# Finer signals in the middle thread of an audio-tower kernel: half transposes, pairs of batches, high parts first

## The chip, the cores and the metric

One NeuronCore of a Trainium2 chip runs the whole kernel. The metric is the device time of one execution in microseconds. Before the change three runs gave a median of 885.82 us (882.95 to 889.16). TensorE is called PE here, VectorE DVE, ScalarE ACT, GpSimd POOL, as in the profile.

## The reference

The input x is 16 batches x 256 tokens x 192 channels, fp32. Five blocks follow one another:

```
h = windowed attention(x)                       # 256 -> 128 tokens per batch, 12 heads of 16, max over token pairs for q
h = h + LN(LN(h) + proj(kernel attention(LN(h))))   # 64 random features, exp(proj - |t|^2/2), kv products, normalised
h = h + MoE(LN(h))                              # router: mean over tokens, softmax, top 1 of 3 experts, 192-768-192, exact gelu
h = h + selective scan(LN(h))                   # delta = softplus(x Wd + b); state 16 per channel, scanned along the 128 tokens
h = h + LN(ffn(LN(h)))                          # 192-128-192, relu
```

`_layernorm` is (x - mean) / sqrt(var + 1e-5) over the 192 channels.

## The kernel before, in words

**Tiling.** The 16 batches are worked in four groups (g = 0 to 3) of four batches (GB = 4). A tile of a group has its 128 channels (or tokens) on the partitions and 4 x 128 = 512 columns. The 192 channels are held as 128 + 64; the last 64 are held twice (`xn[:, :, C:C+CR]` is a copy of `xn[:, :, P:C]`, made by `duplicate`, L1318), so that a transposed second half fills 128 rows too.

**Products.** Large products are made of fp16 pieces. `hi_parts` (ACT, L626 and L627) casts the transposed group from PSUM banks 3 and 4 to `x_h` and `x_d`; `lo_parts` (DVE, L1326 and L1330, for the router's group L1328) makes the remainders `x_l` and `x_e`. A product (`split_mm`, L833 to L837) is five matmuls with these pieces.

**Three threads.** Each engine's program is written out ahead by `program`: steps s = 0 to 5, and in step s the threads attention(s), middle(s-1) and scan(s-2) are cut into segments (a `yield` ends one) which are sorted by the times in `T_TIMES`, `M_TIMES` and `S_TIMES`. So each engine has one fixed order of instructions, in which segments of the three threads take turns, and an instruction that waits holds up whatever stands behind it, of whichever thread. There is no barrier between steps. The change leaves the three lists alone. Step 1 holds attention and middle, steps 2 and 3 all three threads, step 4 middle and scan, step 5 the last scan alone.

**The middle thread of a group**, in the order of its 34 segments:
- Layernorm 0. DVE takes moments (`bn_stats`, `bn_aggr`, L1304 and L1307), POOL makes `ln_ve` = var + eps (L455), `ln_nu` = -mean (L456), `ln_rs` = pow(ln_ve, -1/2) (L458), `ln_nm` = ln_nu x ln_rs (L460), ACT applies them batch by batch (`apply`, L682), DVE duplicates the last 64 channels, PE transposes (`to_channels`: four transposes to bank 3, L937, four to bank 4, L939, and one signal `gT` at the end), ACT and DVE make the parts.
- Queries and keys of the kernel attention: six tiles by `split_mm` into banks 5, 3, 4, 5, 3, 4; ACT squares one half (L695), DVE copies the other (L1430). Values (L699). Features of the queries (L1034, exp L705).
- For each batch b: key features (`features_k`, L1046, banks 3 and 4), exp (L712), key-value product (L1059, bank 5), masked copy (L1439). PE does the product of b and then the features of b+1.
- Numerators and denominators (L1070, 48 small matmuls; `p_num` signals after each 24). DVE adds the small constant (L1446), inverts (L1448), multiplies batch by batch (L1453) and duplicates (L1456), after both signals. Then transposes, parts, projection, residual (L1463).
- Layernorm 1: moments, POOL's four steps, ACT's `apply` to `xn`, DVE times gamma (L1470) and plus `h` (L1473), each one instruction over 768 columns. POOL has added beta to `h` before.
- Layernorm 2 (as 0), router on DVE (sums over tokens L1482 and L1483, logits L1093 and L1094 on PE, L1492 to L1503), experts (gelu L735 and L736, second product L1118 and L1120, residual L1513).
- Layernorm 3 (as 0). DVE copies both banks to `s_x` (L1522, L1523) and only then makes the low parts; PE makes the two products for delta; DVE scales them (`s_z`, L1528); ACT does Abs, Exp(-), Ln(1+) over both halves at once (L747, L749, L751, 1024 columns); DVE makes `s_dt` (L1533).

**The scan thread** of a group starts with `s_dt`: ACT exp (L759), ACT minus one (L768), POOL times `s_x` (`weigh`, L542), DVE with PE's product (L1545), DVE scan (L1554), DVE product (L1561), for 24 tiles. On POOL the layernorm 0 of the next group (segment M0) stands ahead of the first `weigh` (segment S0). In the last two groups PE adds up the products (L1185), in the others POOL (L535). The final feed-forward with its own two layernorms is the scan's tail.

## Time and profile before

| | us |
|---|---|
| median of three runs | 885.82 |
| the profiled execution | 886.64 |
| its span, first to last instruction | 884.9 |
| PE busy | 695.6 (79%) |
| DVE busy | 613.2 (69%) |
| ACT busy | 387.2 (44%) |
| POOL busy | 346.9 (39%) |

Busy PE counts matmuls whose ends are modelled. The mean granted PE clock is 0.898 of full speed; at full speed (2.4 GHz) a 512-column fp16 matmul follows the one before it by 0.215 us, at the lower level (1.2 GHz) by 0.43 us. The DMA engines move little after the first 200 us. In the rows of a timeline the first two numbers are start and duration in us; what stands in brackets at the end is the engine's idle time before the instruction, and who ended it.

### The profile page before, as it was taken

To read this page: it belongs to the slowest core of one execution; us is meant where nothing else is said; L and a number is where in the kernel's file an instruction comes from. 1 tells how busy PE (TensorE), PEld (TensorE's weight loads), DVE (VectorE), ACT (ScalarE), POOL (GpSimd) and SP (SyncE) were. 2 spreads that over 40 slices of the span, in tenths; PEclk is the share of its full clock that TensorE was granted. 3 is DMA by queue.
4 is the path that set the end of the run, shared out by engine and by line. 5 is a ranking of instruction groups with operands and counts; after the bars stand their busy time and mean duration, and the time that the engine had idled before them with its cause. 6 is when DMAs were issued, how large, how long until landed. Compare 5 with 4: busy or idle time off the path is not lost.

```text
span 884.9 us, 12920 instructions
## 1 busy us (share of the span) xinstructions
PE 695.6 (79%) x4626; PEld 480.0 (54%) x4626; DVE 613.2 (69%) x1070; ACT 387.2 (44%) x644; POOL 346.9 (39%) x432
## 2 busy tenths in 40 slices
PE   3876699577589997787689996887599978749974
PEld 1665459566345774476245763585256736615542
DVE  3477564755478679965697789956684596359983
ACT  3256463454546353425546433523654333255420
POOL 5023240321067657633357656612323241224531
PEclk9988699879789998999699998999799889979995
DMA  5132310200000000000000000000000000000000
GB/s 187 37 128 83 122 60 13 72 13 1 1 13 1 13 1 13 0 14 1 18 13 1 13 1 0 1 2 1 19 1 1 1 1 2 1 18 1 1 1 18
DMA packets 8877, 19.59 MB, mean 22 GB/s; under 512 B 1992, under 2 KB 4712, under 8 KB 8048
## 3 DMA queue, kind: packets, MB, share of 16 engines
q1 hardware_dynamic: 7088, 15.63, 5.0%
q10 hardware_dynamic: 1728, 3.15, 1.2%
q8 instruction: 39, 0.64, 0.3%
q14 instruction: 22, 0.18, 0.1%
HBM read 17.20 MB, written 1.57 MB: 21 GB/s over the span
## 4 chain that ended last, share of the span: by engine, by line
PE 48%; DVE 29%; issue 9%; ACT 7%; POOL 5%; DMA 1%; DVEq 0%; POOLq 0%; SPq 0%; ACTq 0%
DVE scan_arena L1554 6%; PE ps L833 5%; PE ps L837 4%; PE ps L836 4%; PE ps L835 4%; PE ps L834 4%; PE ps L1118 3%; PE ps L1070 3%; PE ps L903 3%; PE ps L1046 2%; DVE scan_arena L1545 2%; PE ps L1059 2%; PE ps L1034 2%; DVE scan_arena L1561 2%; POOL ln_rs L458 2%
## 5 line engine op out<-in xcount | busy, mean ns | idle before, releaser
L542 POOL TENSOR_TENSOR scan_arena<-scan_arena,s_x 128x512 f32<-128x512 f32 x96 | 127.3, 1326 | 164.7 <-ACT scan_arena L768 164.7
L833 PE MATMUL ps<-x_h,sw_h 128*128 128x512 f16 x200 | 82.5, 412 | 80.9 <-DVE scan_arena L1561 27.9
L759 ACT ACTIVATE scan_arena<-s_dt,a_all 128x512 f32<-128x512 f32 x96 | 68.4, 716 | 57.6 <-DVE scan_arena L1554 57.5
L1554 DVE TENSOR_TENSOR_SCAN scan_arena<-scan_arena 128x512 f32<-128x512 f32 x48 | 82.5, 1719 | 1.6
L836 PE MATMUL ps<-x_d,sw_d 128*128 128x512 f16 x200 | 82.3, 412 | 0.0
L837 PE MATMUL ps<-x_e,sw_d 128*128 128x512 f16 x200 | 82.1, 411 | 0.0
L835 PE MATMUL ps<-x_h,sw_l 128*128 128x512 f16 x200 | 82.0, 410 | 0.0
L834 PE MATMUL ps<-x_l,sw_h 128*128 128x512 f16 x200 | 81.9, 409 | 0.0
L833 PEld LDWEIGHTS ps<-x_h,sw_h 128*128 128x128 f16 x200 | 20.8, 104 | 110.8 <-DVE scan_arena L1561 35.4
L535 POOL TENSOR_TENSOR scan_arena<-scan_arena 128x512 f32<-128x512 f32 x44 | 68.1, 1547 | 9.7 <-DVE scan_arena L1561 9.7
L1561 DVE SCALAR_TENSOR_TENSOR scan_arena<-ps,scan_arena 128x512 f32<-128x512 f32 x96 | 65.8, 686 | 5.6 <-PE ps L837 3.7
L446 POOL TENSOR_TENSOR t_qm<-t_qa,headmask 128x1024 f32<-128x1024 f32 x16 | 30.4, 1901 | 86.3 <-DVE t_qa L1335 86.3
L768 ACT ACTIVATE scan_arena<-scan_arena 128x512 f32<-128x512 f32 x96 | 59.6, 625 | 1.3
L1554 DVE TENSOR_TENSOR_SCAN scan_arena<-scan_arena,ps 128x512 f32<-128x512 f32 x48 | 58.6, 1220 | 1.6
L632 ACT ACTIVATE t_p<-t_p 128x512 f32<-128x512 f32 x48 | 30.1, 626 | 54.2 <-DVE t_p L1370 54.0
L455 POOL TENSOR_SCALAR ln_ve<-ln_mv 128x4 f32<-128x4 f32 x16 | 3.7, 230 | 122.5 <-DVE ln_mv L1307 122.5
L1545 DVE SCALAR_TENSOR_TENSOR ps<-ps,ra_all,scan_arena 128x512 f32<-128x512 f32 x48 | 36.0, 750 | 12.2 <-PE ps L837 6.7
L1366 DVE TENSOR_REDUCE t_mx<-ps 128x4 f32<-128x512 f32 x48 | 32.6, 680 | 16.2 <-PE ps L903 15.9
L1351 DVE TENSOR_TENSOR t_p<-ps,t_p 128x512 f16<-128x512 f32 x48 | 32.5, 681 | 14.5 <-ACT t_p L642 14.4
L1545 DVE SCALAR_TENSOR_TENSOR scan_arena<-ps,ra_all,scan_arena 128x512 f32<-128x512 f32 x48 | 35.5, 739 | 7.7 <-POOL scan_arena L542 7.7
L1513 DVE SCALAR_TENSOR_TENSOR h<-ps,m_w,h 128x192 f32<-128x192 f32 x16 | 6.7, 418 | 44.8 <-PE ps L1120 44.8
L903 PE MATMUL ps<-t_ka,t_qm 128*128 128x128 f32 x256 | 37.5, 308 | 0.0
(279 smaller groups left out, 1876.6 us busy)
## 6 DMA issues: line engine op xcount, KB each, us to landing
scan_arena<-in_w_scan_dram SPq DMA_DIRECT2D x5, 1280.0 KB
x_raw<-in_x_t_dram ACTq DMA_DIRECT2D x12, 256.0 KB, 2.6
scan_arena<-in_w_exp_dram SPq DMA_DIRECT2D x3, 768.0 KB
w<-in_w_dram SPq DMA_DIRECT2D x1, 1728.0 KB
out_dram<-scan_arena SPq DMA_DIRECT2D x4, 384.0 KB, 2.6
scan_arena<-in_w_att_dram SPq DMA_DIRECT2D x1, 1152.0 KB
scan_arena<-in_w_att_dram SPq DMA_DIRECT2D x1, 576.0 KB
s_dt<-in_x_t_dram SPq DMA_DIRECT2D x2, 256.0 KB, 5.7
```

Source lines behind the costliest of these rows:

```text
L535: tt(s_acc[:, half, :], s_acc[:, half, :], s_h[:, k % NH, :], ALU.add).then_inc(s_sum.sem, 1)
L542: tt(s_w[:, i % NW, :], s_w[:, i % NW, :], s_x[:, i // N1, :], ALU.mult).then_inc(s_wxs.sem, 1)
L759: act(s_a[:, i % NA_, :], s_dt[:, i // N1, :], ACT.Exp, scale=a_all[:, i:i + 1]).then_inc(s_as.sem, 1)
L833: mm(o, a[0], b[0], start=True, stop=False)
L834: mm(o, a[0], b[1], start=False, stop=False)
L835: mm(o, a[1], b[0], start=False, stop=False)
L836: mm(o, a[2], b[2], start=False, stop=False)
L837: return mm(o, a[3], b[3], start=False, stop=True)
L903: last = mm(o, t_qm[:, w, 2 * j:2 * j + 2, :], t_ka[:, w, :], start=True, stop=True)
L1545: stt(out=scan_in(g, i), in0=o, scalar=ra_all[:, i:i + 1], in1=w, op0=ALU.mult, op1=ALU.mult).then_inc(s_bx.sem, 1)
L1554: e.tensor_tensor_scan(s_h[:, i % NH, :], s_a[:, i % NA_, :], scan_in(g, i), 0.0, ALU.mult, ALU.add).then_inc(s_hs.sem, 1)
L1561: stt(out=st, in0=bank(scan_bank(g, k, 1)), scalar=1.0 / WS, in1=st, op0=ALU.mult, op1=ALU.mult).then_inc(s_pr.sem, 1)
```

## The change

All of it is in the middle thread; the scan thread gets one more wait.
- `gT` signals twice per transposed group: after bank 3 (which needs no duplicate) and after bank 4. PE starts a batch's transposes when that batch is normalised. `hi_parts`, `lo_parts` and the router's sum over bank 3 wait for their own bank.
- `eps` and the negated mean go from POOL to DVE, behind the moments.
- In layernorm 1, ACT's `apply` is gone. DVE makes (y - mean) x gamma in four instructions behind the moments and, one segment earlier than before, times rstd plus `h` in four more; POOL makes the pow alone. The moments of layernorm 2 stay in their segment.
- The first three query/key tiles, and the first of the two delta products, do the three matmuls that need only high parts first and the two with low parts later; the first tile's `p_qk` comes after eleven matmuls.
- PE does the key features of b+1 ahead of the key-value product of b.
- The normalisation of the attention works by pairs of batches, each after its own `p_num`.
- The copies to `s_x` go from DVE to ACT, behind `hi_parts`; the `s_z` to `s_dt` chain works by halves.

The diff, without the lines that only give the signals their new counts:

```diff
@@ -451,12 +451,13 @@
...
-                wait(e, ln_aggr, g, GB * (k + 1))
-                e.tensor_scalar(ln_ve[:, :], ln_mv[:, :, 1], EPS, None, ALU.add).then_inc(ln_eps.sem, 1)
-                e.tensor_scalar(ln_nu[:, :], ln_mv[:, :, 0], -1.0, None, ALU.mult).then_inc(ln_eps.sem, 1)
-                wait(e, ln_eps, g, 2 * k + 2)
-                tt(ln_rs[:, :], ln_ve[:, :], minus_half[:, :], ALU.pow).then_inc(ln_pow.sem, 1)
-                wait(e, ln_pow, g, k + 1)
+                n = k - int(k > 1)
+                wait(e, ln_eps, g, k + 1)
+                tt(ln_rs[:, :], ln_ve[:, :], minus_half[:, :], ALU.pow).then_inc(ln_rstd.sem if k == 1 else ln_pow.sem, 1)
+                if k == 1:
+                    return
+                wait(e, ln_pow, g, n + 1)
+                wait(e, ln_neg, g, n + 1)
                 tt(ln_nm[:, :], ln_nu[:, :], ln_rs[:, :], ALU.mult).then_inc(ln_rstd.sem, 1)
@@ -622,8 +623,9 @@
...
                 q = g % 2
-                wait(e, gT, g, n + 1)
+                wait(e, gT, g, 2 * n + 1)
                 act(x_h[:, q, :], bank(3), ACT.Copy).then_inc(g_hi.sem, 1)
+                wait(e, gT, g, 2 * n + 2)
                 act(x_d[:, q, :], bank(4), ACT.Copy).then_inc(g_hi.sem, 1)
@@ -717,7 +719,6 @@
...
                 yield
-                apply(g, 1, p_y)
                 yield
@@ -740,18 +741,26 @@
...
                 hi_parts(g, 3)
-                yield
-                yield
-
-                wait(e, s_zs, g, 2)
-                act(s_u[:, :, :], s_z[:, :, :], ACT.Abs).then_inc(s_abs.sem, 1)
-                wait(e, s_abs, g, 1)
-                act(s_u[:, :, :], s_u[:, :, :], ACT.Exp, scale=-1.0).then_inc(s_exp.sem, 1)
-                wait(e, s_exp, g, 1)
-                act(s_u[:, :, :], s_u[:, :, :], ACT.Ln, bias=1.0).then_inc(s_ln.sem, 1)
+                again(e, s_wxs, g, NT)
+                act(s_x[:, 1, :], bank(4), ACT.Copy).then_inc(s_xc.sem, 1)
+                wait(e, g_lo, g, 7)
+                act(s_x[:, 0, :], bank(3), ACT.Copy).then_inc(s_xc.sem, 1)
+                yield
+                yield
+
+                for s in range(2):
+                    wait(e, s_zs, g, s + 1)
+                    act(s_u[:, s, :], s_z[:, s, :], ACT.Abs).then_inc(s_abs.sem, 1)
+                    wait(e, s_abs, g, s + 1)
+                    act(s_u[:, s, :], s_u[:, s, :], ACT.Exp, scale=-1.0).then_inc(s_exp.sem, 1)
+                for s in range(2):
+                    wait(e, s_exp, g, s + 1)
+                    act(s_u[:, s, :], s_u[:, s, :], ACT.Ln, bias=1.0).then_inc(s_ln.sem, 1)
                 yield
             def scan_exp(g, i):
+                if i == N1:
+                    wait(e, s_dlt, g, 2)
                 if i >= NA_:
@@ -836,6 +845,16 @@
...
+            def high_x(o, w, x):
+
+                mm(o, w[0], x[0], start=True, stop=False)
+                mm(o, w[1], x[0], start=False, stop=False)
+                mm(o, w[2], x[2], start=False, stop=False)
+
+            def low_x(o, w, x):
+                mm(o, w[0], x[1], start=False, stop=False)
+                return mm(o, w[3], x[3], start=False, stop=True)
+
             def weights(c0, n):
@@ -931,13 +950,20 @@
...
-            def to_channels(src):
-
-                for b in range(GB):
-                    tr(bank(3, P, T * b, T * b + T), src[:, b, 0:P], ident[:, :])
-                for b in range(GB):
-                    last = tr(bank(4, P, T * b, T * b + T), src[:, b, P:C + CR], ident[:, :])
-                return last
+            def to_channels(g, ready, doubled):
+
+                for b in range(GB):
+                    ready(b)
+                    last = tr(bank(3, P, T * b, T * b + T), xn[:, b, 0:P], ident[:, :])
+                last.then_inc(gT.sem, 1)
+                doubled()
+                for b in range(GB):
+                    last = tr(bank(4, P, T * b, T * b + T), xn[:, b, P:C + CR], ident[:, :])
+                last.then_inc(gT.sem, 1)
+
+            def normalised(g, n):
+
+                to_channels(g, lambda b: wait(e, ln_norm, g, GB * n + b + 1), lambda: wait(e, ln_dup, g, n + 1))
@@ -985,16 +1011,14 @@
...
                 yield
-                wait(e, ln_dup, g, 1)
                 again(e, s_zs, g, 2)
...
                     e.wait_ge(c_bcs, 5)
-                to_channels(xn).then_inc(gT.sem, 1)
+                normalised(g, 0)
                 yield
                 wait(e, g_hi, g, 2)
-                wait(e, g_lo, g, 2)
                 if g == 0:
@@ -1002,17 +1026,20 @@
...
-                def qk_tile(j):
-                    if j >= 3:
-                        wait(e, p_cp, g, j - 2)
-                        wait(e, p_sq, g, j - 2)
-                    split_mm(bank(ROT[j % 3]), weights(A_Q + P * j, P), group_x(q, 0, GT)).then_inc(p_qk.sem, 1)
+                def qk(j):
+                    return bank(ROT[j % 3]), weights(A_Q + P * j, P), group_x(q, 0, GT)
                 for j in range(3):
-                    qk_tile(j)
+                    if j:
+                        wait(e, g_lo, g, j)
+                    high_x(*qk(j))
+                for j in range(3):
+                    low_x(*qk(j)).then_inc(p_qk.sem, 1)
                 yield
                 for j in range(3, 6):
-                    qk_tile(j)
+                    wait(e, p_cp, g, j - 2)
+                    wait(e, p_sq, g, j - 2)
+                    split_mm(*qk(j)).then_inc(p_qk.sem, 1)
                 yield
@@ -1053,14 +1080,14 @@
...
                     wait(e, p_vs, g, 2)
+                    if b + 1 < GB:
+                        features_k(b + 1)
                     if b:
...
                     last.then_inc(p_kvp.sem, 1)
-                    if b + 1 < GB:
-                        features_k(b + 1)
                     yield
@@ -1071,20 +1098,19 @@
...
                 yield
-                wait(e, p_dup, g, 1)
                 wait(e, p_ek, g, GB)
-                to_channels(xn).then_inc(gT.sem, 1)
+                to_channels(g, lambda b: wait(e, p_att, g, b + 1 + (b + 1) % 2), lambda: wait(e, p_dup, g, 2))
                 yield
                 wait(e, g_hi, g, 4)
-                wait(e, g_lo, g, 4)
-                for b in range(GB):
+                for b in range(GB):
+                    if b == 0:
+                        wait(e, g_lo, g, 4)
                     last = split_mm(bank(ROT[b // 2], P, C * (b % 2), C * (b % 2) + C), group_x(q, T * b, T), weights(A_P, C))
...
                     yield
-                wait(e, ln_dup, g, 2)
-                to_channels(xn).then_inc(gT.sem, 1)
+                normalised(g, 1)
                 yield
@@ -1128,18 +1154,22 @@
...
                 yield
-                wait(e, ln_dup, g, 3)
                 wait(e, m_act, g, 2 * GB)
-                to_channels(xn).then_inc(gT.sem, 1)
+                normalised(g, 2)
                 yield
                 wait(e, g_hi, g, 8)
-                wait(e, g_lo, g, 8)
                 if g == 0:
...
                     e.wait_ge(c_hi[NCH - 1], 2)
-                wait(e, s_xc, g, 2)
                 for s in range(2):
-                    scan_product(bank((5, 3)[s]), 2 * NT + s, q).then_inc(s_dps.sem, 1)
+                    n, o = 2 * NT + s, bank((5, 3)[s])
+                    w = (sw_h[:, n, :], sw_l[:, n, :], sw_d[:, n, :], sw_d[:, n, :])
+                    if s:
+                        wait(e, s_xc, g, 2)
+                    high_x(o, w, group_x(q, 0, GT))
+                    if s == 0:
+                        wait(e, g_lo, g, 8)
+                    low_x(o, w, group_x(q, 0, GT)).then_inc(s_dps.sem, 1)
                 yield
@@ -1314,19 +1344,26 @@
...
-                wait(e, ln_norm, g, GB * ((1, 3, 4)[n]))
+                wait(e, ln_norm, g, GB * (n + 1))
                 e.tensor_copy(xn[:, :, C:C + CR], xn[:, :, P:C]).then_inc(ln_dup.sem, 1)
...
                 ln_moments(g, k, src, ln_st, ln_mv, ln_stats, ln_aggr, ready)
+                wait(e, ln_aggr, g, GB * (k + 1))
+                ts(ln_ve[:, :], ln_mv[:, :, 1], EPS, None, ALU.add).then_inc(ln_eps.sem, 1)
+                if k != 1:
+                    ts(ln_nu[:, :], ln_mv[:, :, 0], -1.0, None, ALU.mult).then_inc(ln_neg.sem, 1)
...
                 q = g % 2
+                wait(e, g_hi, g, 2 * n + 1)
+                tt(x_l[:, q, :], bank(3), x_h[:, q, :], ALU.subtract).then_inc(g_lo.sem, 1)
                 wait(e, g_hi, g, 2 * n + 2)
-                tt(x_l[:, q, :], bank(3), x_h[:, q, :], ALU.subtract).then_inc(g_lo.sem, 1)
                 if n == 2:
...
                 else:
+                    if n == 3:
+                        wait(e, s_xc, g, 1)
                     tt(x_e[:, q, :], bank(4), x_d[:, q, :], ALU.subtract).then_inc(g_lo.sem, 1)
@@ -1440,20 +1477,22 @@
...
                     yield
-                wait(e, p_num, g, 2)
                 num = (ps[:, 3:5, :].rearrange("p a (b c) -> p (a b) c", c=256)[:, :, 0:KV]
                        .rearrange("p b (n c) -> p b n c", c=D + 1))
-                ts(p_n[:, :, :], num[:, :, :, D], M * 1e-6, None, ALU.add).then_inc(p_den.sem, 1)
-                wait(e, p_den, g, 1)
-                e.reciprocal(p_r[:, :, :], p_n[:, :, :]).then_inc(p_rec.sem, 1)
-                wait(e, p_rec, g, 1)
                 wait(e, p_xbs, g, 1)
-                wait(e, gT, g, 1)
-                for b in range(GB):
-                    tt(xn[:, b, 0:C].rearrange("p (n d) -> p n d", n=H), num[:, b, :, 0:D],
-                       p_r[:, b, :].unsqueeze(2).to_broadcast([P, H, D]), ALU.mult).then_inc(p_att.sem, 1)
-                wait(e, p_att, g, GB)
-                e.tensor_copy(xn[:, :, C:C + CR], xn[:, :, P:C]).then_inc(p_dup.sem, 1)
+                wait(e, gT, g, 2)
+                for j in range(2):
+                    r = slice(2 * j, 2 * j + 2)
+                    wait(e, p_num, g, j + 1)
+                    ts(p_n[:, r, :], num[:, r, :, D], M * 1e-6, None, ALU.add).then_inc(p_den.sem, 1)
+                    wait(e, p_den, g, j + 1)
+                    e.reciprocal(p_r[:, r, :], p_n[:, r, :]).then_inc(p_rec.sem, 1)
+                    wait(e, p_rec, g, j + 1)
+                    for b in (2 * j, 2 * j + 1):
+                        tt(xn[:, b, 0:C].rearrange("p (n d) -> p n d", n=H), num[:, b, :, 0:D],
+                           p_r[:, b, :].unsqueeze(2).to_broadcast([P, H, D]), ALU.mult).then_inc(p_att.sem, 1)
+                    wait(e, p_att, g, 2 * j + 2)
+                    e.tensor_copy(xn[:, r, C:C + CR], xn[:, r, P:C]).then_inc(p_dup.sem, 1)
                 yield
@@ -1464,22 +1503,28 @@
...
                 moments(g, 1, p_y, lambda b: wait(e, p_ys, g, b // 2 + 1))
-                yield
-                yield
-                wait(e, ln_norm, g, 2 * GB)
-                tt(p_y[:, :, :], xn[:, :, 0:C], bc[:, R_AG, :].unsqueeze(1).to_broadcast([P, GB, C]), ALU.mult).then_inc(p_g.sem, 1)
-                wait(e, p_g, g, 1)
+                wait(e, ln_aggr, g, 2 * GB)
+                for b in range(GB):
+                    stt(out=p_y[:, b, :], in0=p_y[:, b, :], scalar=ln_mv[:, b, 0:1], in1=bc[:, R_AG, :], op0=ALU.subtract,
+                        op1=ALU.mult).then_inc(p_g.sem, 1)
+                yield
+                wait(e, ln_rstd, g, 2)
                 wait(e, p_be, g, 1)
-                tt(hg, hg, p_y[:, :, :], ALU.add).then_inc(p_h.sem, 1)
-                yield
-                moments(g, 2, hg, lambda b: wait(e, p_h, g, 1))
+                for b in range(GB):
+                    wait(e, p_g, g, b + 1)
+                    stt(out=hg[:, b, :], in0=p_y[:, b, :], scalar=ln_rs[:, b:b + 1], in1=hg[:, b, :], op0=ALU.mult,
+                        op1=ALU.add).then_inc(p_h.sem, 1)
+                yield
+                yield
+                moments(g, 2, hg, lambda b: wait(e, p_h, g, b + 1))
                 yield
...
                 yield
-                wait(e, g_hi, g, 6)
+                wait(e, g_hi, g, 5)
                 if g == 0:
...
                 e.reduce_sum(m_ma[:, :], bank(3).rearrange("p (b t) -> p b t", b=GB), AX.X).then_inc(m_mean.sem, 1)
+                wait(e, g_hi, g, 6)
                 e.reduce_sum(m_mr[:, :], bank(4, CR).rearrange("p (b t) -> p b t", b=GB), AX.X).then_inc(m_mean.sem, 1)
@@ -1517,20 +1562,17 @@
...
                 yield
-                wait(e, g_hi, g, 8)
-                again(e, s_wxs, g, NT)
-                e.tensor_copy(s_x[:, 0, :], bank(3)).then_inc(s_xc.sem, 1)
-                e.tensor_copy(s_x[:, 1, :], bank(4)).then_inc(s_xc.sem, 1)
                 lo_parts(g, 3)
...
                 yield
-                wait(e, s_ln, g, 1)
                 wait(e, s_zs, g, 2)
                 again(e, s_as, g, NT)
-                stt(out=s_dt[:, :, :], in0=s_z[:, :, :], scalar=0.0, in1=s_u[:, :, :], op0=ALU.max, op1=ALU.add).then_inc(s_dlt.sem, 1)
+                for s in range(2):
+                    wait(e, s_ln, g, s + 1)
+                    stt(out=s_dt[:, s, :], in0=s_z[:, s, :], scalar=0.0, in1=s_u[:, s, :], op0=ALU.max, op1=ALU.add).then_inc(s_dlt.sem, 1)
                 yield
```

## Rows read from the trace of the kernel before

**Rows 1.** The page, busy us by engine.

```profile
PE 695.6 (79%) x4626; PEld 480.0 (54%) x4626; DVE 613.2 (69%) x1070; ACT 387.2 (44%) x644; POOL 346.9 (39%) x432
```

**Rows 2.** Busy by stretch: length, PE, PEld, DVE, ACT, POOL, PE clock, DMA, GB/s.

```profile
45.00:100.00 55.00, 36.87 (x334) 30.72 (x335) 41.07 (x73) 27.59 (x44) 12.58 (x15) 0.79 0.35 129
100.00:240.00 140.00, 108.04 (x850) 87.92 (x848) 77.72 (x156) 69.10 (x114) 32.67 (x37) 0.85 0.08 27
240.00:435.00 195.00, 162.00 (x1108) 108.32 (x1108) 149.65 (x265) 91.91 (x160) 104.86 (x115) 0.93 0.02 7
...
630.00:790.00 160.00, 134.44 (x780) 88.47 (x780) 99.47 (x180) 61.80 (x103) 46.10 (x70) 0.89 0.01 1
```

**Rows 3.** Timeline, end of step 1, layernorm 3 to the first scan tile.

```profile
217.60 0.23 POOL L455 TENSOR_SCALAR ln_ve<-ln_mv 128x4 f32<-128x4 f32 x1 [17.55 <-DVE ln_mv L1307]
...
220.82 1.86 ACT L682 ACTIVATE xn<-h,ln_nm,ln_rs 128x192 f32<-128x192 f32 x4 [4.87 <-POOL ln_nm L460]
...
222.72 0.29 DVE L1318 COPY xn<-xn 128x256 f32<-128x256 f32 x1 [3.10 <-ACT xn L682]
...
225.07 0.60 ACT L626 ACTIVATE x_h<-ps 128x512 f16<-128x512 f32 x1 [1.91 <-PE ps L939]
...
226.19 0.69 DVE L1522 COPY s_x<-ps 128x512 f32<-128x512 f32 x1 [2.30 <-ACT x_d L627]
...
228.77 0.59 PE L833 MATMUL ps<-x_h,sw_h 128*128 128x512 f16 x1 [2.71 <-DVE x_e L1330]
...
233.24 0.75 DVE L1528 TENSOR_SCALAR arena<-ps,dbias 128x512 f32<-128x512 f32 x1 [1.38 <-PE ps L837]
...
236.18 1.28 ACT L751 ACT_TABLE_LOAD   x1
...
238.57 1.23 DVE L1533 SCALAR_TENSOR_TENSOR s_dt<-arena 128x1024 f32<-128x1024 f32 x1 [2.88 <-ACT arena L751]
...
243.09 1.26 POOL L542 TENSOR_TENSOR scan_arena<-scan_arena,s_x 128x512 f32<-128x512 f32 x1
```

**Rows 4.** Timeline, first and last of the same stretch, steps 2 and 4.

```profile
412.21 0.23 POOL L455 TENSOR_SCALAR ln_ve<-ln_mv 128x4 f32<-128x4 f32 x1 [4.07 <-DVE ln_mv L1307]
...
437.01 1.26 POOL L542 TENSOR_TENSOR scan_arena<-scan_arena,s_x 128x512 f32<-128x512 f32 x1
...
769.16 0.23 POOL L455 TENSOR_SCALAR ln_ve<-ln_mv 128x4 f32<-128x4 f32 x1 [3.47 <-DVE ln_mv L1307]
...
792.49 1.27 POOL L542 TENSOR_TENSOR scan_arena<-scan_arena,s_x 128x512 f32<-128x512 f32 x1 [11.62 <-ACT scan_arena L768]
```

**Rows 5.** Timeline, layernorm 1: step 1, and L1470 of step 2.

```profile
166.81 0.20 POOL L460 TENSOR_TENSOR ln_nm<-ln_nu,ln_rs 128x4 f32<-128x4 f32 x1
...
169.93 0.96 DVE L1473 TENSOR_TENSOR h<-h,arena 128x768 f32<-128x768 f32 x1
...
172.49 2.05 PE L905 MATMUL ps<-t_kr,t_qmr 128*128 128x128 f32 x8 [5.61 <-DVE t_p L1370]
...
348.91 1.96 DVE L1470 TENSOR_TENSOR arena<-xn,bc 128x768 f32<-128x768 f32 x1
```

**Rows 6.** Groups by line and shape, DVE: count | busy us, mean ns | idle.

```profile
L1470 DVE TENSOR_TENSOR arena<-xn,bc 128x768 f32<-128x768 f32 x4 | 6.2, 1545 | 3.1 <-ACT xn L682 3.1
...
L1473 DVE TENSOR_TENSOR h<-h,arena 128x768 f32<-128x768 f32 x4 | 5.4, 1341 | 0.1
```

**Rows 7.** Timeline, step 1: attention's normalisation on DVE.

```profile
152.92 0.21 DVE L1446 TENSOR_SCALAR arena<-ps 128x48 f32<-128x48 f32 x1 [4.85 <-PE ps L1070]
...
153.65 1.15 DVE L1453 TENSOR_TENSOR xn<-ps,arena 128x192 f32<-128x192 f32 x4
```

**Rows 8.** Timeline, step 1: transposes and router sums after layernorm 2.

```profile
179.02 0.90 PE L937 MATMUL ps<-ident,xn 128*128 128x128 f32 x4 [2.67 <-DVE xn L1318]
...
181.93 0.69 DVE L1482 TENSOR_REDUCE m_ma<-ps 128x4 f32<-128x512 f32 x1 [1.37 <-ACT x_d L627]
```

**Rows 9.** Groups by line and shape, DVE: query/key copies.

```profile
L1430 DVE TENSOR_SCALAR arena<-ps 64x512 f32<-64x512 f32 x24 | 16.0, 679 | 4.0 <-PE ps L837 3.9
```

18 lines of the change are left out of this document (9 added, 9 removed).

## The prediction

> **What bounds the kernel now.** I read the page first. No engine is full: PE is busy 79% of the span, DVE 69% [rows 1], and the page's chain that ended last changes between PE and DVE all the time. So the time is not a sum of one engine's work; it is made of stretches with different limits. The table by stretch tells them apart [rows 2]: the four steps that hold a middle thread last about 140, 195, 195 and 160 us (step 3 repeats step 2), and PE's granted clock is lowest where PE pauses most (0.85 in step 1, 0.89 in step 4, against 0.93). Steps 0 and 5 hold no middle thread and stay as they are. I went through the timelines of the four steps and found three kinds of stretch: the end of each step, where all engines follow one serial chain of the middle thread; the query/key, key-value and expert stretches, where PE works without a gap; and the stretch around layernorms 1 and 2, where DVE is full in steps 2 and 3, and waits on the chain in step 1.
>
> The end of a step is what the reader should look at [rows 3]. From the last moments of layernorm 3 to the first scan product on POOL everything follows one thread: POOL 217.60, ACT's apply 220.82 (4.87 idle before it), the duplicate 222.72, the first cast 225.07, the copies 226.19, PE 228.77, the second delta product scaled at 233.24, softplus with a table load of 1.28, s_dt 238.57, the scan's first product 243.09. That is 25.5 us in step 1. It takes 24.8 in step 2 and 23.3 in step 4 [rows 4]; step 3 repeats step 2. So some 98 us of the run are spent in four such chains, and most edits are in them.
>
> **Part by part.** The sum is made against the profiled execution, 886.64 us (span 884.9 and 1.7 around it), which is 0.8 above the median of the three runs.
>
> *End of a step, step 1.* (a) eps on DVE: the pow starts 0.62 after 217.60 now; it will start behind one short DVE instruction (0.17 to 0.21, as L1446 in [rows 7]) and needs no second POOL instruction first: 0.35 less. (b) Half transposes: from the end of the duplicate (223.01) to the first cast (225.07) PE does eight transposes in 2.06 us; the four into bank 3 now run beside the duplicate, and the first cast beside the last four: 1.1 less. (c) The copies to s_x leave DVE, where they stood ahead of the low parts: from 226.19, two pitches of 0.6: 1.2 less. On ACT they run beside DVE's x_l, and only x_e waits for one of them. (d) Low parts: now two more pitches of 0.6 and then PE at 228.77. With the high part first, PE starts with the second cast, and its three matmuls (1.3 us at this clock) cover the low parts: 1.3 less. (e) Softplus by halves: when the second half of s_z is there (233.24 + 0.75), Abs and Exp of the first are done. From there to s_dt it took 4.6, of which a load is 1.28 and each of the three functions 1.1; halves leave half of the first two: 1.0 less. The loads stay as many, since Abs, Exp, Abs, Exp, Ln, Ln changes the table once, as before. (f) Only half of s_dt (1.23) stands before the scan, and the next layernorm 0, whose POOL part stands ahead of the first scan product, is 0.35 shorter: 0.6 less together. Sum 5.5. In steps 2 and 3 DVE carries work of the other two threads through this stretch, which the middle thread does not shed, and I take 1.0 off: 4.5 each. In step 4 the first Exp needs a table load of its own, which now hides behind the second product, but feed-forward work lies on DVE: 5.5. **Sum of the four ends: 20.0.**
>
> *Layernorm 1.* In step 1 ln_nm starts at 166.81, ACT applies, DVE multiplies and ends the second instruction at 170.89 [rows 5], and only then comes the attention thread's reduction, for which PE has been idle 5.61 us at 172.49. After: four pieces with gamma lie beside the pow; the other four start when the pow is there and DVE is done with the attention segment between (some 167.0) and end at 168.3: 2.6 less. What does a piece cost? Four of 128x192 took 1.15 together [rows 7], one instruction of 768 columns 0.96 [rows 5]: eight pieces 2.3, two long ones 1.9. The Trainium skill (VectorE: DVE Perf Modes, Rules for kernel authors) says to minimize the number of instructions, and its formula, (N + 151)/0.96 ns for an fp32 tensor_tensor, gives 2.86 against 1.91 as an estimate; by it the term would be 0.5 smaller in each group. The row has the pieces overlap, so I take 0.4 more. In steps 2 to 4 DVE is nearly full here. All eight long instructions took 6.2 + 5.4 [rows 6]; less step 1's 1.9, that is 3.2 per group, and the pieces cost 2.3: 0.9, and 0.3 more because POOL's product comes earlier without ln_nm: 1.2 less in steps 2 and 3; in step 4, where DVE is less full, I take 1.4. **Sum 6.4.** The bounds: beside POOL each piece could take twice as long (1.96 against 0.96), then the term is nothing in steps 2 and 3; or all four groups gain as step 1, 10.4.
>
> *Layernorm 2 and router.* In step 1 PE was idle 2.67 before the transposes and DVE 1.37 before the first sum [rows 8]. The casts come 1.1 earlier (b), the pow 0.35 (a), and the sum over bank 3 runs beside the second cast instead of behind it, 0.6: 2.1. In steps 2 and 3 DVE has no gap here: nothing. Step 4: 0.35. **Sum 2.4** (bounds 0 and 4).
>
> *Layernorm 0.* At most (a) and (b), where PE or DVE wait for the parts: 0.6, 0.3, 0.3, 0.7. **Sum 1.9** (bounds 0 and 5.6, all of it in all groups).
>
> *Attention's normalisation.* DVE is idle 4.85 before L1446 [rows 7] while PE does its 48 matmuls. The first pair's division and multiplication move into that gap; what stays behind the last matmul is half of the 1.9 us from L1446 to the end of L1453, and half a duplicate. But PE is busy with the attention thread until the transposes, so the gain is in the casts: 0.9, 0.8, 0.8, 0.6. **Sum 3.1** (bounds 0 and 5).
>
> *High parts first, queries and keys.* PE reaches these tiles when the low parts have long been made, so there is nothing to win, and the three tiles end after 11, 13 and 15 matmuls instead of 5, 10 and 15. Each copy takes 0.68 [rows 9]: the third now ends 3 x 0.68 behind matmul 11 (2.4 + 2.0 = 4.4 us from the start) instead of 0.68 behind matmul 15 (3.9). DVE passes on 0.4 late: **1.5 lost** (bounds: nothing; 1.3 per group lost, the delay of the first copy).
>
> *Key features first.* Both orders wait for the same exp, and PE works through the loop with hardly a gap. ACT's exp starts earlier, which nobody waits for: nothing. The cover is PE's own work; were PE faster, each b would gain some 1.0.
>
> *Small instructions.* Seven short ones per group more on DVE, and a second adding, inversion and duplicate: 1.0 us of work, of which a third to a half stands where DVE is full: **1.3 lost**.
>
> The sum is 20.0 + 6.4 + 2.4 + 1.9 + 3.1 - 1.5 - 1.3 = 31.0 us. The last three gains (7.4) are on engines which three threads share in a fixed order, and an early arrival will now and then meet another thread's instruction: I take 3 off. 28 less than 886.6 is 858.6, and 0.8 lower on the scale of the median: **858 us**. For other engines the change is small: ACT loses 16 applies and gains 8 copies.
>
> **Rivals.** (1) *The ends give half.* What is late next is POOL: the first scan product stands behind layernorm 0 of the next group, whose moments stand behind s_dt, the final feed-forward's last two instructions and the attention thread's last residual. If these keep their places in time, the ends give 10 instead of 20: 868. For it: in step 2 the L542 of 437.01 is not behind any wait for ACT, but behind POOL's own work [rows 4]. Against: they all stand behind s_z in DVE's order, so they move with it. (2) *The pieces meet POOL.* In this trace a DVE instruction with two SBUF inputs took 1.96 where it takes 0.96 alone [rows 5]. If each of the eight pieces waits out one POOL product (1.26 [rows 3]), a group pays 8 x 1.26 = 10 us; in steps 2 and 3, where DVE is full, the 1.2 gained turn into 6 to 7 lost: 858 + 15 = 873. The Trainium skill (SBUF — State Buffer, SBUF: two separate sides) has it that the port pair is an exclusive lock and the loser fully blocks; by that rule this case would be the normal one wherever POOL is busy, but POOL is busy half of step 2 [rows 2], and the trace agrees with the blocking and not with one block per piece. (3) *Most of it was hidden.* The transposes and casts are covered by PE work of other threads, so that only layernorm 1 (6.4) stays: 880. Against: the idle times in [rows 3, 8]. (4) *Slower: the clock.* PE's granted clock was 0.93 in step 2 and 0.79 between 45 and 100 us, where PE paused more [rows 2]. If PE, starting early and pausing between high and low parts, is granted 0.79 in steps 2 and 3, their 2 x 162 busy us take 324 x (0.93/0.79 - 1) = 57 more: 915. It decides where this is 28, at a clock of 0.855 in both steps. Against: the change takes pauses away and adds at most 1 us each. That the change does nothing of what it says is excluded by the code, except for the key features.
>
> **Chances.** Forecast 0.64; (1) 0.16; (2) 0.07; (3) 0.08; (4) 0.05. About 1% (8.9 us) is what a measurement here can tell from no change. Faster by over 1% (below 877) are the forecast, (1) and (2): 0.87. Within 1%: (3), 0.08. Slower: 0.05. The range: downwards the full 31 and the upper bounds of layernorm 0 to 2 in part, and 8 us of PE work at the step ends (ten matmuls of 0.43 instead of 0.215 per group) that a better clock could give back: 844. Upwards it takes in (1) and (2): 875.
>
> **What would show it.** In the profile after, the stretch from the last moments of layernorm 3 to the first scan product takes about 20 us instead of 25.5, 24.8 and 23.3, and steps 2 and 3 some 188 instead of 195. Between second cast and first delta matmul there is no idle PE. PE's wait of 5.61 in step 1 is below 3.5. The eight pieces take 0.3 each in step 1 and below 0.5 in steps 2 and 3; over 0.8 would mean (2). The third copy of the first three query/key tiles ends 0.3 to 0.5 later behind the first matmul. It would be wrong if the ends shorten by under 3 us each, or if the clock of steps 2 and 3 falls below 0.9.

## The result, and the profile after

The changed kernel takes **865.67 us** (median of 4 runs, 863.93 to 866.05), beside 885.17 for the kernel before on the same chip: a ratio of 0.9766, 95% interval 0.9741 to 0.9791. The forecast was 858 with a range of 844 to 875. The profiled execution took 863.93, with a span of 862.2: 22.7 us less than before, where the sum had promised 28.

The page of the changed kernel, busy us by engine; it answers [rows 1]:

```profile
PE 698.8 (81%) x4626; PEld 480.7 (56%) x4626; DVE 616.2 (71%) x1130; ACT 386.6 (45%) x648; POOL 338.6 (39%) x396
```

PE and DVE are each busy some 3 us longer than before, so what was gained is waits. The changed kernel's stretches from the first layernorm of steps 1, 2, 3 and 4 on (columns as in [rows 2]):

```profile
98.87:228.67 129.80, 109.48 (x850) 88.80 (x848) 79.72 (x177) 69.79 (x116) 31.30 (x30) 0.87 0.09 30
228.67:422.65 193.98, 165.71 (x1108) 109.96 (x1108) 150.40 (x272) 90.68 (x159) 101.91 (x107) 0.91 0.03 7
422.65:616.35 193.70, 164.30 (x1108) 108.80 (x1108) 150.69 (x272) 89.24 (x155) 98.42 (x100) 0.93 0.02 6
616.35:752.80 136.45, 120.46 (x734) 82.11 (x734) 92.25 (x172) 50.22 (x87) 41.47 (x59) 0.92 0.01 2
```

Steps 2 and 3 take 194 us; some 188 were forecast for them. Their clocks are 0.91 and 0.93, so the clock did not fall below the 0.9 that rival (4) needs, and PE's wait of 5.61 us in step 1 is now 2.56. Where in a step? POOL's pow (before L458, after L456) marks every layernorm. Here are the marks of layernorms 1 and 2 in step 2, first the kernel before, then the changed one:

```profile
343.11 2.02 POOL L458 TENSOR_TENSOR ln_rs<-ln_ve,minus_half 128x4 f32<-128x4 f32 x1
...
358.34 1.04 POOL L458 TENSOR_TENSOR ln_rs<-ln_ve,minus_half 128x4 f32<-128x4 f32 x1
```

```profile
330.22 1.12 POOL L456 TENSOR_TENSOR ln_rs<-ln_ve,minus_half 128x4 f32<-128x4 f32 x1 [4.34 <-DVE ln_ve L1353]
...
348.49 1.02 POOL L456 TENSOR_TENSOR ln_rs<-ln_ve,minus_half 128x4 f32<-128x4 f32 x1 [5.99 <-DVE ln_ve L1353]
```

15.23 us before, 18.27 after: this stretch became 3.0 longer. All intervals between such marks, steps 1 / 2 / 3 / 4 (worked out from the starts of the pows; layernorm 0 of step 1 is counted from the start of the span):

| from, to | before | after | change, sum |
|---|---|---|---|
| start to layernorm 0 of step 1 | 100.32 | 98.87 | -1.4 |
| layernorm 0 to 1 | 65.36 / 101.28 / 101.60 / 84.43 | 64.84 / 101.55 / 101.61 / 82.84 | -1.8 |
| layernorm 1 to 2 | 9.02 / 15.23 / 15.24 / 12.98 | 6.97 / 18.27 / 18.32 / 12.96 | **+4.1** |
| layernorm 2 to 3 | 43.52 / 54.49 / 54.67 / 42.24 | 41.15 / 55.42 / 55.03 / 40.65 | -2.7 |
| layernorm 3 to next layernorm 0 (step 4: to the end) | 23.61 / 22.92 / 22.86 / 115.13 | 16.84 / 18.74 / 18.74 / 109.40 | **-20.8** |

The ends of the steps gave what was forecast (20.0). Layernorm 1, for which 6.4 were forecast, gained in step 1 and lost in steps 2 and 3. The timeline of the changed kernel at the end of step 1, in the order of [rows 3]:

```profile
211.58 0.17 DVE L1353 TENSOR_SCALAR ln_ve<-ln_mv 128x4 f32<-128x4 f32 x1
...
214.03 1.86 ACT L684 ACTIVATE xn<-h,ln_nm,ln_rs 128x192 f32<-128x192 f32 x4 [4.05 <-POOL ln_nm L461]
...
215.93 0.29 DVE L1348 COPY xn<-xn 128x256 f32<-128x256 f32 x1 [1.99 <-ACT xn L684]
...
216.46 0.60 ACT L627 ACTIVATE x_h<-ps 128x512 f16<-128x512 f32 x1
...
218.25 0.59 PE L850 MATMUL ps<-x_h,sw_h 128*128 128x512 f16 x1
...
221.53 0.75 DVE L1569 TENSOR_SCALAR arena<-ps,dbias 128x512 f32<-128x512 f32 x1 [0.33 <-PE ps L856]
...
225.76 1.30 DVE L1575 SCALAR_TENSOR_TENSOR s_dt<-arena 128x512 f32<-128x512 f32 x2 [1.78 <-ACT arena L758]
...
230.13 1.27 POOL L543 TENSOR_TENSOR scan_arena<-scan_arena,s_x 128x512 f32<-128x512 f32 x1 [0.18 <-ACT scan_arena L777]
```

From the first row to the last it is 18.55 us, against 25.49 in [rows 3]. The same two points in steps 2 and 4 of the changed kernel, for [rows 4]:

```profile
403.66 0.17 DVE L1353 TENSOR_SCALAR ln_ve<-ln_mv 128x4 f32<-128x4 f32 x1
...
423.89 1.27 POOL L543 TENSOR_TENSOR scan_arena<-scan_arena,s_x 128x512 f32<-128x512 f32 x1
...
752.55 0.17 DVE L1353 TENSOR_SCALAR ln_ve<-ln_mv 128x4 f32<-128x4 f32 x1
...
770.39 1.27 POOL L543 TENSOR_TENSOR scan_arena<-scan_arena,s_x 128x512 f32<-128x512 f32 x1 [8.69 <-ACT scan_arena L777]
```

20.2 instead of 24.8, and 17.8 instead of 23.3.

The place of the loss, DVE in step 1 and in step 2 of the changed kernel, then what POOL and PE did meanwhile in step 2:

```profile
165.89 1.41 DVE L1515 SCALAR_TENSOR_TENSOR h<-arena,ln_rs,h 128x192 f32<-128x192 f32 x4
...
330.05 1.40 DVE L1508 SCALAR_TENSOR_TENSOR arena<-arena,ln_mv,bc 128x192 f32<-128x192 f32 x4
...
335.20 3.31 DVE L1515 SCALAR_TENSOR_TENSOR h<-arena,ln_rs,h 128x192 f32<-128x192 f32 x4
338.44 0.74 DVE L1587 SCALAR_TENSOR_TENSOR scan_arena<-ps,ra_all,scan_arena 128x512 f32<-128x512 f32 x1
...
343.24 0.69 DVE L1403 TENSOR_REDUCE t_mx<-ps 128x4 f32<-128x512 f32 x1 [2.08 <-PE ps L922]
```

```profile
334.68 1.27 POOL L543 TENSOR_TENSOR scan_arena<-scan_arena,s_x 128x512 f32<-128x512 f32 x1
...
335.93 0.71 POOL L534 COPY scan_arena<-scan_arena 128x512 f32<-128x512 f32 x1
336.60 1.37 POOL L543 TENSOR_TENSOR scan_arena<-scan_arena,s_x 128x512 f32<-128x512 f32 x1
```

```profile
339.23 0.61 PE L842 MATMUL ps<-x_h,sw_h 128*128 128x512 f16 x1 [1.57 <-DVE scan_arena L1587]
...
341.34 2.75 PE L922 MATMUL ps<-t_ka,t_qm 128*128 128x128 f32 x16
```

The four pieces that write `h` take 3.31 us in step 2 (and in step 3); in step 1, where POOL runs nothing meanwhile, the same four took 1.41. Behind them in DVE's order stands the scan tile's L1587, on which PE waits, and behind PE's scan product stand the scores (L922), on which DVE then waits 2.08 us.

### The profile page after: what moved, and what is told of

Read it like the earlier page. It is cut to its first block, busy times and chain, and to the rows that moved or that the text cites. A ratio compares the mean times of both kernels' runs of the same rounds, so it can differ in the third digit from the quotient of the medians.

```text
span 862.2 us, 12957 instructions
## 1 busy us (share of the span) xinstructions
PE 698.8 (81%) x4626; PEld 480.7 (56%) x4626; DVE 616.2 (71%) x1130; ACT 386.6 (45%) x648; POOL 338.6 (39%) x396
## 4 chain that ended last, share of the span: by engine, by line
PE 47%; DVE 29%; issue 9%; ACT 8%; POOL 5%; DMA 1%; DVEq 0%; POOLq 0%; SPq 0%; ACTq 0%
DVE scan_arena L1596 6%; PE ps L842 5%; PE ps L846 4%; PE ps L845 4%; PE ps L844 4%; PE ps L843 4%; PE ps L1144 4%; PE ps L1097 3%; POOL scan_arena L543 3%; PE ps L1073 2%; PE ps L1061 2%; PE ps L922 2%; DVE scan_arena L1587 2%; DVE t_mx L1403 2%; PE ps L1088 2%
## 5 line engine op out<-in xcount | busy, mean ns | idle before, releaser
L543 POOL TENSOR_TENSOR scan_arena<-scan_arena,s_x 128x512 f32<-128x512 f32 x96 | 123.4, 1286 | 161.1 <-ACT scan_arena L777 161.1
L842 PE MATMUL ps<-x_h,sw_h 128*128 128x512 f16 x192 | 78.3, 408 | 65.3 <-DVE scan_arena L1603 26.9
L536 POOL TENSOR_TENSOR scan_arena<-scan_arena 128x512 f32<-128x512 f32 x44 | 73.4, 1668 | 16.3 <-DVE scan_arena L1603 16.2
L845 PE MATMUL ps<-x_d,sw_d 128*128 128x512 f16 x192 | 78.3, 408 | 0.0
L846 PE MATMUL ps<-x_e,sw_d 128*128 128x512 f16 x192 | 78.2, 408 | 0.0
L844 PE MATMUL ps<-x_h,sw_l 128*128 128x512 f16 x192 | 78.2, 407 | 0.0
L843 PE MATMUL ps<-x_l,sw_h 128*128 128x512 f16 x192 | 78.1, 407 | 0.0
L456 POOL TENSOR_TENSOR ln_rs<-ln_ve,minus_half 128x4 f32<-128x4 f32 x16 | 16.6, 1040 | 120.6 <-DVE ln_ve L1353 120.6
L1587 DVE SCALAR_TENSOR_TENSOR ps<-ps,ra_all,scan_arena 128x512 f32<-128x512 f32 x48 | 36.0, 751 | 10.4 <-PE ps L846 5.9
L1587 DVE SCALAR_TENSOR_TENSOR scan_arena<-ps,ra_all,scan_arena 128x512 f32<-128x512 f32 x48 | 35.6, 741 | 5.6 <-POOL scan_arena L543 5.5
L922 PE MATMUL ps<-t_ka,t_qm 128*128 128x128 f32 x256 | 39.4, 318 | 0.0
L922 PEld LDWEIGHTS ps<-t_ka,t_qm 128*128 128x128 f32 x256 | 37.8, 231 | 1.8 <-issue 1.0
```

Of the source, the lines that this page charges most:

```text
L536: tt(s_acc[:, half, :], s_acc[:, half, :], s_h[:, k % NH, :], ALU.add).then_inc(s_sum.sem, 1)
L543: tt(s_w[:, i % NW, :], s_w[:, i % NW, :], s_x[:, i // N1, :], ALU.mult).then_inc(s_wxs.sem, 1)
L842: mm(o, a[0], b[0], start=True, stop=False)
L843: mm(o, a[0], b[1], start=False, stop=False)
L844: mm(o, a[1], b[0], start=False, stop=False)
L845: mm(o, a[2], b[2], start=False, stop=False)
```

## The experiments

Each kernel is the changed one with one difference, timed beside the kernel before. All ratios are to that kernel. The theory after the first comparison of traces was that the *place* of the later four pieces costs the time (eight pieces and a wait stand ahead of a scan tile); its rival was *contention*: the pieces are slow because both of their inputs are in SBUF, where POOL works too. A third, for experiment 3, was the *clock*: in this stretch of step 2 the changed kernel was granted 0.65, the kernel before 0.77.

**1. The later pieces behind the next scan group** (one segment later, where the multiplication stood before):

```diff
                     stt(out=p_y[:, b, :], ... op1=ALU.mult).then_inc(p_g.sem, 1)
+                yield
...
-                yield
```

> The second four pieces of layernorm 1 (times rstd plus h) go back one segment, to 19, where the two long instructions stood; all else as in the changed kernel. Place theory: in steps 2 and 3 the pieces stand ahead of a scan tile's first DVE instruction, for which PE waits, and PE's next score products then come late; moved back, scan tile 17 of steps 2 and 3 comes 2 to 3 us earlier relative to the tile before it, and the time is 4 to 6 us below the changed kernel's 865.7, about 861. Contention theory: the four pieces took 3.3 us beside POOL instead of 1.2 and will do so here too; the time stays within 2 us of 865.7. Step 1 has no scan and stays as it is under both.

Measured: 858.59 us (856.49 to 861.29), ratio 0.9681 (0.964 to 0.9721). The pieces still took 2.34 us in steps 2 and 3:

```profile
337.37 2.34 DVE L1516 SCALAR_TENSOR_TENSOR h<-arena,ln_rs,h 128x192 f32<-128x192 f32 x4
```

Some 7 us came back (6 against the second measurement of the changed kernel, 864.36). That is the direction of the place theory, which had 4 to 6, and DVE's wait for the scores in step 2 fell from 2.08 us to 0.22. But the pieces also became a microsecond shorter, so the run alone does not separate the two.

**2. Both sets of pieces a segment later** (the first four in the segment where the later four were):

```diff
                 moments(g, 1, p_y, ...)
+                yield
                 wait(e, ln_aggr, g, 2 * GB)
...
-                yield
```

> As the run before, and the first four pieces (minus mean times gamma) go from segment 17 to 18. Place theory: they held up scan tile 16 by their 1.4 us in steps 2 and 3, and PE behind it; in segment 18 they stand ahead of tile 17 instead, so what is gained at tile 16 (1.5 each) is lost again at tile 17: within 2 us of the run before. If the delay of tile 16 was not theirs, the same time too, but tile 16 stays as late as in the changed kernel.

Measured: 868.44 (867.21 to 869.09), ratio 0.9793 (0.9759 to 0.9827). That is a miss for the place theory: the second set now stands behind the scan group as in experiment 1, yet the time is 10 us longer. The timeline of this kernel shows why, in step 2:

```profile
335.15 4.35 DVE L1509 SCALAR_TENSOR_TENSOR arena<-arena,ln_mv,bc 128x192 f32<-128x192 f32 x4
...
341.34 1.38 DVE L1516 SCALAR_TENSOR_TENSOR h<-arena,ln_rs,h 128x192 f32<-128x192 f32 x4
```

The slowness moved from one line to the other: the four pieces that stand there take 3.31 or 4.35 us, the other four 1.4.

**3. Layernorm 1 as before, all else changed** (ACT's `apply`, two instructions of 768 columns, moments behind them):

```diff
+                wait(e, ln_norm, g, 2 * GB)
+                tt(p_y[:, :, :], xn[:, :, 0:C], bc[:, R_AG, :]..., ALU.mult).then_inc(p_g.sem, 1)
...
+                tt(hg, hg, p_y[:, :, :], ALU.add).then_inc(p_h.sem, 1)
```

> Layernorm 1 alone goes back to the old form (ACT applies, DVE two long instructions in segment 19), all other parts of the change stay. By the prediction's term this is 6.4 us slower than the changed kernel: 872. Place theory: step 1 loses 2 to 3 us, steps 2 and 3 gain some 3 each, step 4 stays: 863, faster than the changed kernel. Clock theory (the loss of steps 2 and 3 is PE's low granted clock, 0.64 between 330 and 348 us, and not the pieces): steps 2 and 3 do not gain, 868.

Measured: 857.06 (854.23 to 859.59), ratio 0.9665 (0.9623 to 0.9707). By the term of the prediction this kernel should have been 6.4 us slower than the changed one; it is 8.6 faster. Its intervals from layernorm 1 to 2 are 8.57 / 14.39 / 14.39 / 12.54, together 6.6 less than in the changed kernel. Its long instructions took 1.96 and 1.25 in step 2, as their kind did before [rows 5]:

```profile
337.82 1.96 DVE L1508 TENSOR_TENSOR arena<-xn,bc 128x768 f32<-128x768 f32 x1
339.81 1.25 DVE L1511 TENSOR_TENSOR h<-h,arena 128x768 f32<-128x768 f32 x1
```

So the long instructions are 1.3 us longer there than in step 1 (3.21 against twice 0.96), the eight pieces 1.9 (4.71 against 2.8). The clock theory had 868 for this kernel. It is out by two more profiles as well: in the same stretch of step 2 the second profile of the changed kernel had a clock of 0.76 and took 18.00 us, and that of experiment 4 had 0.69 and took 15.83 (the clock is the third number from the end):

```profile
330.91:348.91 18.00, 13.08 (x89) 7.48 (x87) 15.90 (x33) 3.95 (x6) 9.07 (x11) 0.76 0.05 16
```

```profile
331.97:347.80 15.83, 12.97 (x80) 6.97 (x76) 14.22 (x33) 3.95 (x6) 8.76 (x11) 0.69 0.07 18
```

**4. Contention by itself.** The mixed attention y stays in the two PSUM accumulators in which it arises, so each of the eight pieces has one input in PSUM. Order, shapes and counts of DVE's instructions are those of the changed kernel:

```diff
-                    stt(out=p_y[:, 2 * j:2 * j + 2, :], in0=bank(ROT[j], ...
+                    stt(out=bank(ROT[j], ...), in0=bank(ROT[j], ...
...
-                    stt(out=hg[:, b, :], in0=p_y[:, b, :], scalar=ln_rs[:, b:b + 1], in1=hg[:, b, :], ...
+                    stt(out=hg[:, b, :], in0=Y[:, b, :], scalar=ln_rs[:, b:b + 1], in1=hg[:, b, :], ...
```

> The changed kernel (865.7 us), with one difference: the mixed attention y of layernorm 1 is kept in the two accumulators in which it arises, instead of in SBUF; order, shapes and counts of VectorE's instructions stay. Each of the four pieces at L1508 and of the four at L1515 then has one of its inputs in PSUM. Contention theory (the four pieces that write hg took 3.31 us in steps 2 and 3 against 1.41 us in step 1 because both of their inputs are in SBUF, where GpSimd's scan work reads and writes at the same time): the four take 1.4 to 1.7 us in steps 2 and 3, tile 17 of both comes some 1.7 us earlier, and the whole is 3 to 5 us shorter: 861 to 863. Place theory (what counts is only that eight pieces stand ahead of tile 17 and its rows, the slow ones are slow for their small size or for their waits): they stay over 2.8 us, and the time stays within 1 us of 865.7. The removal of the later group (858.6) measured both at once, this one the duration alone.

Measured: 858.65 (858.45 to 859.28), ratio 0.9688 (0.9658 to 0.9718). Groups by line, over all four steps: first the changed kernel, then this one (busy us, mean ns):

```profile
L1515 DVE SCALAR_TENSOR_TENSOR h<-arena,ln_rs,h 128x192 f32<-128x192 f32 x16 | 10.4, 712 | 0.0
```

```profile
L1520 DVE SCALAR_TENSOR_TENSOR h<-ps,ln_rs,h 128x192 f32<-128x192 f32 x16 | 5.5, 409 | 0.0
```

For single pieces of step 2 the trace gives shortest, median and longest in ns, again the changed kernel first:

```profile
L1515 DVE SCALAR_TENSOR_TENSOR h<-arena,ln_rs,h x4: 405/862/1410, 335.2 to 338.1; 128x192 f32<-128x192 f32 x4
```

```profile
L1520 DVE SCALAR_TENSOR_TENSOR h<-ps,ln_rs,h x4: 409/409/409, 336.9 to 337.8; 128x192 f32<-128x192 f32 x4
```

DVE of this kernel in step 2, and its reduction of the scores in step 3, with the same reduction of the changed kernel behind it:

```profile
336.85 1.38 DVE L1520 SCALAR_TENSOR_TENSOR h<-ps,ln_rs,h 128x192 f32<-128x192 f32 x4
...
342.54 0.69 DVE L1403 TENSOR_REDUCE t_mx<-ps 128x4 f32<-128x512 f32 x1 [1.31 <-PE ps L922]
...
532.98 0.68 DVE L1403 TENSOR_REDUCE t_mx<-ps 128x4 f32<-128x512 f32 x1
```

```profile
537.32 0.69 DVE L1403 TENSOR_REDUCE t_mx<-ps 128x4 f32<-128x512 f32 x1 [2.13 <-PE ps L922]
```

With nothing moved, 3.31 becomes 1.38 and the run is 6 to 7 us shorter (865.67 or 864.36 to 858.65), more than the 3 to 5 expected. An input in PSUM is not faster by itself: in step 1, without POOL, the four take 1.39 here and 1.41 in the changed kernel. Contention is shown as a cause; that place plays no part beside it is not shown. The intervals from layernorm 1 to 2 are 6.82 / 15.83 / 14.43 / 11.92, together 7.5 less than in the changed kernel. The 4.9 us of DVE (10.4 to 5.5) are most of that; the rest is what follows them, such as the wait for the scores, which falls from 2.08 to 1.31 in step 2 and from 2.13 to nothing in step 3. The clock has a share in step 3: this kernel's two stretches, with the same instructions, took 15.83 us at a clock of 0.69 and 14.43 at 0.92. The Trainium skill (SBUF — State Buffer, SBUF: two separate sides) describes a port pair that a VectorE instruction with two SBUF inputs and a GpSimd instruction can hold only in turn, "an exclusive lock, not a bandwidth split"; the trace agrees, with pieces of 409 ns each and no spread once one input is in PSUM. A single piece can still run unblocked: the shortest of the four with SBUF inputs took 405.

**5. Both remedies together**, the edits of 1 and 4:

> Both remedies for layernorm 1 together: y kept in PSUM, and the four pieces that write hg behind the next scan group. Contention theory: the pieces take 1.4 us there too, against 2.34 us with y in SBUF, in steps 2 and 3: 2 x 0.9 less than the 858.6 of the later place alone, 856 to 857. If place matters by itself (the chain to tile 17 without the pieces ahead of it), it should be 2 us or more below the 858.65 of y in PSUM alone; if the two remedies remove the same loss, it ends within 2 us of both, 857 to 860.

Measured: 855.77 (853.67 to 856.93), ratio 0.9661 (0.9634 to 0.9687), beside 864.36 for the changed kernel on the same chip. The pieces took 1.36. The median is 2.8 to 2.9 below each remedy alone, but the intervals of the ratios overlap, and the profile does not put that difference where the edit is: the intervals from layernorm 1 to 2 sum to 48.6 us, against 49.0 with y in PSUM alone and 50.0 with the later place alone (56.5 in the changed kernel, 52.5 before, 49.9 in experiment 3). Another 2.8 us are missing from its intervals from layernorm 0 to 1, where nothing differs, and step 4 there had the better clock described at the end. So the two remedies remove mostly the same loss: slow pieces cost much where a scan tile and PE stand behind them, and little at the later place (2.34 us instead of 1.36, for 1.3 us over four steps). The median is the lowest here, yet not told apart from that of experiment 3 (0.9661 and 0.9665): even without contention the eight pieces are worth about nothing against the old layernorm 1.

**6. Half transposes undone** (PE waits for all four batches and the duplicate, does all eight transposes, then gives both signals; the order by bank stays):

```diff
-                last.then_inc(gT.sem, 1)
...
-                last.then_inc(gT.sem, 1)
+                last.then_inc(gT.sem, 2)
```

> The transposed groups are handed over whole again (PE waits for all batches and the duplicate, one signal after both banks, low parts and the router's sum after both casts); the rest as in the changed kernel. By the prediction (b) is worth 1.1 us at each of four step ends, and some 0.6 to 1.1 at layernorms 0 and 2 and at the attention in the steps where the chain is bare: 7 us slower than 865.7, about 873, the ends 1 us longer each. Rival: the transposes start no earlier because PE is behind with other threads' work; then under 2 us slower.

Measured: 872.73 (869.67 to 874.75), ratio 0.9849 (0.9814 to 0.9884). It held: 7 us for the halves. In its profile the ends of the steps are 1.2, 0.9, 0.9 and 1.8 us longer, 4.9 together, where 1.1 each was expected.

**7. The copies to `s_x` on DVE again, delta products after all parts**:

```diff
+                e.tensor_copy(s_x[:, 0, :], bank(3)).then_inc(s_xc.sem, 1)
+                e.tensor_copy(s_x[:, 1, :], bank(4)).then_inc(s_xc.sem, 1)
...
-                    high_x(o, w, group_x(q, 0, GT))
...
-                    low_x(o, w, group_x(q, 0, GT)).then_inc(s_dps.sem, 1)
+                    scan_product(bank((5, 3)[s]), 2 * NT + s, q).then_inc(s_dps.sem, 1)
```

> The changed kernel with the high parts at the end of each step put back: VectorE copies the two halves of s_x again, ahead of the low parts, and the two delta products follow with all three parts at once after them. My sum gave this part of the ends of the steps some 2.5 us an end, four times: a kernel of about 875.5. The rival that the ends give half (the order of VectorE and ScalarE there hides it) gives 870. If the copies cost nothing at all, it stays at 865.7.

Measured: 870.25 (867.95 to 872.25), ratio 0.9822 (0.9783 to 0.9861), which is the rival's number. But its profile has the ends of the steps 2.8, 1.2, 1.5 and 2.7 us longer, 8.2 together; in steps 1 and 4 the term of 2.5 is right, in steps 2 and 3 it was half. The same profile is 3.6 us shorter in step 4 between layernorms 0 and 1, where the edit does nothing and a stretch had the better clock (below). Whether the part is worth 4.6 or 8.2 is not settled.

**8. Softplus and `s_dt` whole:**

```diff
-                for s in range(2):
-                    wait(e, s_zs, g, s + 1)
-                    act(s_u[:, s, :], s_z[:, s, :], ACT.Abs).then_inc(s_abs.sem, 1)
+                wait(e, s_zs, g, 2)
+                act(s_u[:, :, :], s_z[:, :, :], ACT.Abs).then_inc(s_abs.sem, 1)
```

> The changed kernel with softplus and s_dt over both halves at once again: three ScalarE instructions of two halves instead of six of one, one s_dt instead of two, and their signals. By my sum, the pipelining of the halves is worth about 1.3 us an end: 871. If fixed costs of the three added ScalarE instructions and the added signals eat it, 866 to 867.

Measured: 868.67 (863.7 to 870.09), ratio 0.9782 (0.9737 to 0.9826). Its ends are 1.0, 0.8, 0.7 and 0.3 longer, 2.8 instead of the 5.2 of the sum. The median agrees (3.0), but its runs spread over 6 us, so by the times alone the part is not told from nothing.

**9 and 10. Attention's normalisation whole**, twice:

```diff
-                for j in range(2):
-                    r = slice(2 * j, 2 * j + 2)
-                    wait(e, p_num, g, j + 1)
-                    ts(p_n[:, r, :], num[:, r, :, D], M * 1e-6, None, ALU.add).then_inc(p_den.sem, 1)
+                wait(e, p_num, g, 2)
+                    ts(p_n[:, :, :], num[:, :, :, D], M * 1e-6, None, ALU.add).then_inc(p_den.sem, 1)
```

> The changed kernel with the normalisation of the attention whole again: one sum with eps, one reciprocal, one duplicate copy over four batches instead of two of each over two, eps still on VectorE. My sum gave the pairs 3.1 us (0.9, 0.8, 0.8, 0.6): 868.8. If the wait of PE for the first batch is hidden behind the scan product ahead of it: 865.7, and below that if the three added VectorE instructions are what counts in steps 2 to 4 (some 0.2 us each): 864.

Measured: 862.11 (860.52 to 866.57), ratio 0.9719 (0.9685 to 0.9753), where the changed kernel had 865.67 in the first measurement.

> The changed kernel with the normalisation of the attention whole, once more, beside the changed kernel on the same chip. The first time the median (862.1) said that the pairs cost 3.5 us, and the profiled execution said that they gain: the stretches from layernorm 0 to layernorm 1 took 65.8, 101.8, 102.5 and 83.1 us against 64.8, 101.6, 101.6 and 82.8, together 2.3 us longer. If the profile is right, this kernel is 1 to 3 us slower than the changed one beside it; if the median is right, it is 3 to 4 us faster; if both are scatter, within 1 us.

Measured: 866.01 (863.61 to 866.69), ratio 0.977 (0.9742 to 0.9798), beside 864.36 for the changed kernel. So the lower median of the first did not come again and is taken for scatter. The first profile had these stretches 2.3 us longer; the second takes that back: its four stretches from layernorm 0 to 1 are 64.7, 101.5, 101.6 and 82.8, those of the changed kernel. The pairs are worth 0 to 2 us, not 3.1. Why nothing arrives is in the timeline of the changed kernel:

```profile
151.81 0.18 DVE L1487 TENSOR_SCALAR arena<-ps 128x24 f32<-128x24 f32 x1 [2.66 <-PE ps L1097]
...
154.56 0.96 PE L957 MATMUL ps<-ident,xn 128*128 128x128 f32 x4
...
155.55 0.60 ACT L627 ACTIVATE x_h<-ps 128x512 f16<-128x512 f32 x1 [0.77 <-PE ps L957]
```

From the end of the last numerator matmul (151.81, where DVE's wait ends) to the first cast it is 3.74 us; with the whole normalisation it is 3.74 as well (153.24 to 156.98 in the first profile). In either case PE does ten matmuls and four transposes of the attention thread in between, and only then the middle thread's transposes (L957).

**11. Both reorderings in the attention undone** (the first query/key tiles with all five parts at once; key features behind the key-value product):

```diff
-                    high_x(*qk(j))
-                for j in range(3):
-                    low_x(*qk(j)).then_inc(p_qk.sem, 1)
+                    split_mm(*qk(j)).then_inc(p_qk.sem, 1)
...
                     last.then_inc(p_kvp.sem, 1)
+                    if b + 1 < GB:
+                        features_k(b + 1)
```

> The changed kernel with both reorderings in the attention undone: the first three query/key tiles with all five parts at once, and the features of the next batch behind the key-value product instead of ahead of it. My sum: 1.5 us faster (high parts first lost 1.5, features first nothing): 864.2 where the changed kernel is at 865.7. The tile starts in the two profiles say nothing is lost at the query/key tiles: then within 1 us of the changed kernel. If features ahead of products do start the exp early enough to matter (tiles 11 to 12 of the scan came 1.4 us closer, tiles 9 to 10 1.3 us further apart), it is 2 to 4 us slower.

Measured: 861.27 (856.28 to 864.64), ratio 0.9721 (0.9686 to 0.9756), against 0.9744 (0.9715 to 0.9774) for the changed kernel beside it. The sign is that of the sum; the intervals of the two ratios overlap and the runs spread over 8 us, so the size is not resolved. In its profile the three copies of step 1 end 4.12 us behind the first matmul, in the changed one 4.46 (113.18 + 1.88 - 110.60), so the 0.3 to 0.5 later of the prediction are there (0.34). The rows of the changed kernel:

```profile
110.60 0.38 PE L850 MATMUL ps<-x_h,aw_h 128*128 128x512 f16 x1
```

```profile
113.18 1.88 DVE L1467 TENSOR_SCALAR arena<-ps 64x512 f32<-64x512 f32 x3 [0.96 <-PE ps L856]
```

Of the 4.4 us by which its profiled execution leads that of the changed kernel, 3.0 stand in step 4 between layernorms 0 and 1, where it had the better clock (below).

**12. The changed kernel once more:**

> The changed kernel itself, once more, beside the next three on one chip, since differences of 2 to 4 us are in question now. Either theory: 864 to 867. The profiled runs so far showed that stretches of 10 to 13 us are granted half the clock in one run and the full clock in another (in step 4 the stretch from layernorm 0 to layernorm 1 took 82.8 us in the changed kernel's profile and 79.2 in that with the copies on VectorE), so that single runs should scatter by about 3 us.

Measured: 864.36 (860.66 to 866.2), ratio 0.9744 (0.9715 to 0.9774).

## Why the prediction was right, and where it was not

The forecast case came: faster by 2.3%, and 865.67 lies in the range, 7.7 us above the point. One term, layernorm 1, came out with the wrong sign. By experiment 3 it is worth a loss of 7 to 9 us where 6.4 were to be gained, 14 to 15 us apart, which is more than the 7.7; the rest of the change gave 30.2 us where the sum without this term, less the 3 taken off, had 21.6. That the total came as near as it did is therefore luck in part.

- **Ends of the steps, 20.0: right in sum (20.8), uneven in its parts.** Step 1, by the rows above: eps on DVE 0.37 (0.62 to 0.25 from `ln_ve` to the pow; forecast 0.35). Duplicate to first cast 0.24 instead of 2.06, so 1.8 (forecast 1.1). From the first cast to the second scaled delta 5.07 instead of 8.17: 3.1 (forecast 1.2 + 1.3). From there to `s_dt` 4.23 instead of 5.33: 1.1 (forecast 1.0). The last part (0.6) gave 0.15, and 0.4 came between pow and `apply`, where nothing was forecast. Single links of step 1 are off by up to 0.7 us. The whole end of step 1 shrank by 6.9 between these points (forecast 5.5), steps 2 and 4 by 4.6 and 5.5 (forecast 4.5 and 5.5): step 1 gave more than its sum, and that makes up for what steps 2 and 3 fell short by between the pows (4.2 and 4.1). Experiments 6 to 8 take the parts out one at a time: 7.1, 4.6 and 3.0 in the medians, 4.9, 8.2 and 2.8 in the ends of their profiles. Rival (1), half, is out, and so is (3), most of it hidden.
- **Layernorm 1, 6.4: this is the step that failed.** It gained 2.05 in step 1 (forecast 2.6). In steps 2 and 3, where 1.2 each were to be gained, 3.0 each were lost; in step 4, where 1.4 were, nothing. The sum counted DVE's time: eight pieces of 2.3 against two long instructions of 3.2. It priced the pieces by a row that had one input in PSUM (0.29 us each, L1453 in [rows 7]), and took the blocking of [rows 5] for a cost of the long form only. Measured in steps 2 and 3, the eight took 1.40 + 3.31 = 4.7. The bound in the text (each piece twice as long, nothing gained) is met by the pieces' own time (4.7 against 2.3), but it left out what stands behind them: the scan tile, PE's product and the scores.
- **Rival (2)** had the mechanism and the wrong size. Its sign, pieces over 0.8 us, came for the later four of steps 2 and 3 (0.83 each), but not every piece waits out a POOL instruction, and only the later four are slow: 1.9 us per step (1.0 in step 4), not 10. It forecast 873. With its mechanism removed (experiment 4) the kernel is at 858.65; that this is nearly the forecast is chance, as experiment 3, with no pieces at all, is at 857.06.
- **Price of a piece:** four took 1.40 without contention, 0.33 to 0.35 each and not 0.29. The prediction's estimate for eight was 2.86, by the formula of the Trainium skill (VectorE: DVE Perf Modes, The TRN2 errata — SBUF-src ops pay a fixed extra latency per instruction), which is given there for `tensor_tensor`. The measured 2.81 of the eight pieces in step 1 agrees with it, so on this point the page was nearer than the row.
- **Attention's normalisation, 3.1:** 0 to 2 (experiments 9 and 10). The step that failed is the gain in the casts: PE's order hides the pairs (3.74 us to the first cast in both forms).
- **Layernorm 2 and router, 2.4:** the intervals from layernorm 2 to 3 shrank by 2.7, by 2.4 in step 1 (forecast 2.1). Steps 2 and 3 are 0.9 and 0.4 longer instead of equal, and step 4 is 1.6 shorter (forecast 0.35). The clock can be all of that: this stretch of step 2 takes 54.2 us at a clock of 1.00 and 55.5 at 0.94 in kernels that do not differ there, and that of step 4 is 40.65 in one profile of the changed kernel and 42.27 in the other.
- **Layernorm 0, high parts first, small instructions:** together with attention's normalisation a gain of 2.2 was forecast between layernorms 0 and 1, and 1.8 was measured. In step 1 the first query/key matmul starts 0.7 earlier behind the pow (110.60 - 98.87 = 11.73 us, before 112.73 - 100.32 = 12.41; forecast 0.6). That key features first are worth nothing was not tested alone.
- **The 3 us taken off** for early arrivals that meet other work were not what was missing: the rest of the change, without layernorm 1, gave 30.2 us (experiment 3, 857.06 against 887.22 for the kernel before, measured beside it), and the sum without its 6.4 was 24.6.

What stays open: how the 6 to 7 us of experiments 1 and 4 divide exactly between the pieces' own time, the waits and the granted clock behind them, and whether the later place is worth anything once the pieces read PSUM.

## What to carry to other kernels

Price a new instruction from a row with its operands in the same memories, beside the same busy engine; a row with one input in PSUM says nothing of one with two in SBUF while POOL works. When a computation that starts in PSUM is cut in pieces, leave it there for as long as the bank is free: here that made 16 pieces 1.9 times faster and the kernel 6 to 7 us shorter, with no instruction moved. And serial chains at the ends of loop steps can be summed: four chains predicted at 20.0 gave 20.8, though single links were off by up to 0.7, while two of the gains amid full engines did not come, one at 0 to 2 us of 3.1 and one with the other sign.

## What the hardware showed besides

A stretch of 9 to 11 us came in two lengths, with no difference in the work. Between the same two scan tiles of step 4 (the thirteenth and fourteenth) the changed kernel had 10.77 us at a granted clock of 0.71; with the reorderings undone it was 8.94 at 1.00 (length, PE, PEld, DVE, ACT, POOL, then the clock):

```profile
676.31:687.08 10.77, 10.77 (x64) 8.97 (x63) 5.25 (x13) 0.72 (x1) 0.17 (x2) 0.71 0.01 2
```

```profile
673.38:682.32 8.94, 8.94 (x70) 7.44 (x69) 5.25 (x13) 0.72 (x1) 0.35 (x2) 1.00 0.01 2
```

PE is busy without a gap in both (six matmul records are missing from the first). Most of the stretch is 48 small matmuls for the numerators of the attention, first the changed kernel, then the one with the reorderings undone:

```profile
677.63 7.27 PE L1097 MATMUL ps<-arena 128*128 128x34 f32 x48
```

```profile
674.70 5.44 PE L1094 MATMUL ps<-arena 128*128 128x34 f32 x48
```

Ahead of them the 512-column matmuls follow one another by 0.22 us in both kernels. Behind them it is 0.43 us in the changed kernel (685.12 to 686.40), which is the lower level, and still 0.22 in the other, the full clock: in the one the clock fell during the small matmuls, in the other not. Four of the fourteen profiles had the short form (8.94 or 8.95 us, clock 0.88 to 1.00), ten the long one (10.6 to 11.8, clock 0.70 to 0.73; the three above 11.1 hold partly other instructions). The whole interval from layernorm 0 to 1 of step 4 takes 79.2 to 80.0 us in the four and 82.5 to 83.1 in the nine long ones with the change. That is 3 us, as much as several of the terms above. It can account for medians of near kernels that differ by 3 to 4 us with nothing to show for it (experiments 9 and 10); that it does is not shown.
